# Two layers of graph attention on one core: scores, masks and contexts in tiles of 64 rows and 32 columns

## The chip, the cores and the metric

One core of one Trainium2 chip. The metric is the device time of one execution in microseconds. Engines: PE multiplies matrices (PEld is its loading of weights), ACT evaluates functions, DVE does vector arithmetic, POOL a few small steps, SP issues the transfers.

## What is computed

Eight graphs (batches) of 1,024 nodes with 128 features, each with its adjacency matrix. First layer: attention with eight heads of 16 features, masked by the adjacency; then a residual and a normalisation. Second layer: graph attention with one head; then the same.

```python
scores = jnp.einsum('bhqd,bhkd->bhqk', q, k) / jnp.sqrt(jnp.float32(d))
scores = jnp.where(mask, scores, jnp.float32(-1000000000.0))
w = jax.nn.softmax(scores, axis=-1)
ctx = jnp.einsum('bhqk,bhkd->bhqd', w, v)
x = _layernorm(x + ctx.transpose(0, 2, 1, 3).reshape(b, n, h * d) @ Wo + bo)
e = f_i[:, :, None] + f_j[:, None, :]
att = softmax(where(adj > 0, where(e >= 0, e, ALPHA * e), NEG), axis=2)
x = _layernorm(x + jnp.einsum('bij,bjo->bio', att, h))
```

## The kernel before

The first layer of a batch is cut into 64 units. `unit_at` (line 87) gives unit u its half of the queries (c: units 0 to 31, then 32 to 63), its tile of 128 keys (t) and its pair of heads (p). A unit's scores are 128 keys by two heads of 512 queries each, and fill a PSUM slot of two banks, one bank for each head. There are three slots, and `ring_plan` (line 94) hands them in turn to units and jobs; a slot is free when the holder three uses back has been read. A fourth pair of banks, `acc`, holds the contexts.

Every engine has its own queue in program order, built by a loop over batches and positions 0 to 63. At position `pos` PE scores unit `pos` (`unit`, line 432), then does the context that `context_at` (line 81) gives, then the jobs that the table `PE_AT` names for the position: the q, k and v products, cc, the transposes ctx0, ctx1, ctxT and x1T, wo, h0, h1 and fi, and the second layer's attention out0 to out7 of an earlier batch. Most jobs use the whole array, 128 rows by 128 columns; cc has 128 rows by 32 columns. ACT (`ACT_AT`), DVE (`DVE_AT`), POOL and SP have such tables too. In a table, `("acc0", 0)` is a job of the same batch and -1 one of the batch before.

- A score (line 444) is two matmuls, one for each head, of 49 rows, 128 key columns and 512 queries. The two heads lie in rows 0 to 48 and 64 to 112, so that a score is two row tiles of 64x128.
- `MASKED_BY` says how a unit is masked. For 21 of the 64 units ("m") PE adds the mask to the scores (lines 449 to 455): in even units by eight matmuls of 128x32 (line 453), in odd units by two of 128x128 (line 455). For the others DVE multiplies the weights by the mask after the exponential (`mask_unit`, line 846; L858), reading them from SBUF ("s", 42 units) or from PSUM ("d", unit 54).
- ACT takes the exponential (`exp_unit`, line 635; L645) and writes one of twelve weight buffers, which is free when the context of the unit twelve before has been summed (`reused`, line 312).
- A context (`context`, line 458; L476) takes two units at once, four heads, six positions after the first of them: four fp32 matmuls of 128 keys by 17 columns (16 features and the denominator), one to each quarter of the partitions of one bank of `acc`, 128x32 tiles. The profile counts each fp32 matmul as two instructions. Bank g belongs to heads 4g to 4g + 3.
- After the eight key tiles of a query half, ACT copies the two banks of `acc` to SBUF (`read_acc`, line 655; L661): acc0 and acc1 for the first half, acc2 and acc3 for the second. PE's first context of the next half waits for this.

Lines of other work that stand in rows: L522 and L523 are the out jobs, L540 cc, L547 and L553 v, L561 ctx0 and ctx1, L585 and L588 h0 and h1, L593 fi.

Of the kernel before, what the change touches and what calls it, by code (L numbers as in the profile page):

```python
# [24 lines left out]
UNITS = 64  # L25
PAIRED = 12

MASKED_BY = ("ssss" "sssm" "ssss" "ssss"
             "ssmm" "msms" "ssmm" "mssm"
             "sssm" "smsm" "sssm" "ssmm"  # L30
             "mssm" "ssdm" "mssm" "sssm")
# [13 lines left out]
}  # L45
ACT_AT = {
# [4 lines left out]
}  # L51
POOL_AT = {
# [10 lines left out]
}  # L63

CONTEXT_AFTER = 6
QPARTS = (0, 0, 1)
KPARTS = (0, 1, 0)
GROWN = 2.0 ** 11
# [12 lines left out]
def context_at(b, pos, batches):  # L81

    me, n = (b, pos - CONTEXT_AFTER) if pos >= CONTEXT_AFTER else (b - 1, pos + UNITS - CONTEXT_AFTER)
    return (me, n // 2) if n % 2 == 0 and 0 <= me < batches else None


def unit_at(u):

    c, n = divmod(u, UNITS // 2)
    t, p = divmod(n, 4)  # L90
    return c, t, p
# [16 lines left out]
def masked_count(b, u):  # L108

    return b * (UNITS - MASKED_BY.count("m")) + u + 1 - MASKED_BY[:u + 1].count("m")  # L110


def build_fast(nc, sems, needed, x, xT, adjT, Wq, Wk, Wv, Wo, bo, W, a, out):


# [2 lines left out]
    HD = D // H  # L118
    T = N // 128
    HALF = N // 2  # L120
    HG = 4
    NG = H // HG
    CONTEXTS = UNITS // 2
    QW = N // 4
    SCALE = 1.0 / float(HD) ** 0.5
    PAIRS = H // 2
    KROWS = len(KPARTS) * HD
    SROWS = KROWS + 1
    HW = D + 2
    VW = 32  # L130
# [12 lines left out]
    with ExitStack() as ctx:  # L143
        def sb(name, shape, dt):
            return ctx.enter_context(nc.sbuf_tensor(name, shape, dt))

        def sem(name):
            return sems.enter_context(nc.semaphore(name))
# [3 lines left out]
        acc = ctx.enter_context(nc.psum_tensor("acc", [128, N], F32))  # L152
# [4 lines left out]
        same = sb("same", [128, 128], BF16)  # L157
# [24 lines left out]
        masks = [sb(f"mask{i}", [128, T, N], BF16) for i in range(2)]  # L182
        qst = [sb(f"qst{i}", [128, PAIRS, N], F16) for i in range(2)]
        kst = [sb(f"kst{i}", [128, PAIRS, N], F16) for i in range(2)]
        vst = [sb(f"vst{i}", [128, T, H, HD + 1], F32) for i in range(2)]
# [30 lines left out]

        atts = sb("atts", [128, 4, T, QW], F32)
        turn1 = sb("turn1", [128, N], F32)
# [4 lines left out]
        ctxT = [sb(f"ctxT{g}", [128, N], F32)[:] for g in range(NG)]  # L223
        ctxn = turn1[:].rearrange("p (t d) -> p t d", t=T)
        x1T = turn1[:]
# [15 lines left out]
        taken = {j: sem(f"{j}_taken") for j in PSUM_JOBS}  # L241
        exp_done = sem("exp_done")
        masked = sem("masked")
        contexts_done = sem("contexts_done")
        acc_read = [sem(f"acc{g}_read") for g in range(NG)]

        wqk_in = sem("wqk_in")
# [7 lines left out]
        unorm_made = sem("unorm_made")  # L255
# [28 lines left out]
        def slot_of(name, me, u=0):  # L284
            return slots[slot[name, me, u]]

        def free_for(name, me, u=0):

            was = holder[name, me, u]
            if was is None:  # L290
                return exp_done, 0
            return released(*was)
# [15 lines left out]
        def weights_of(b, u):  # L308

            return weights[:, (b * UNITS + u) % PAIRED]  # L310

        def reused(b, u):

            return (b * UNITS + u - PAIRED) // 2 + 1

        block = ctx.enter_context(nc.Block())
        bo_row = bo.rearrange("(o d) -> o d", o=1)
# [111 lines left out]
        def _(pe):  # L429
            kw = dict(start=True, stop=True)  # L430

            def unit(b, u):
                c, t, p = unit_at(u)
                ps = slot_of("unit", b, u)
                cols = slice(c * HALF, (c + 1) * HALF)
                if b == 0 and u == 0:
                    pe.wait_ge(consts_made, 2)
                if u == 0:
                    pe.wait_ge(stack_in[b % 2], (b // 2 + 1) * 16 * STACK_DMAS)
                pe.wait_ge(*free_for("unit", b, u))  # L440
                by_pe = MASKED_BY[u] == "m"
                for j in range(2):
                    rows = slice(64 * j, 64 * j + SROWS)
                    mm = pe.matmul(ps[:, j * HALF:(j + 1) * HALF], kst[b % 2][rows, p, t * 128:(t + 1) * 128],  # L444
                                   qst[b % 2][rows, p, cols], start=True, stop=not by_pe)
                if by_pe:
                    pe.wait_ge(masks_made, b * T + t + 1)
                    for j in range(2):
                        to = slice(j * HALF, (j + 1) * HALF)
                        if u % 2 == 0:  # L450
                            for i in range(4):
                                rows = slice(VW * i, VW * (i + 1))
                                mm = pe.matmul(ps[rows, to], same[:, rows], masks[b % 2][:, t, cols], start=False, stop=True)  # L453
                        else:
                            mm = pe.matmul(ps[:, to], same[:], masks[b % 2][:, t, cols], start=False, stop=True)  # L455
                mm.then_inc(full["unit"], 1)

            def context(b, n):

                c, t, p = unit_at(2 * n)  # L460
                g = p // 2
                by = MASKED_BY[2 * n:2 * n + 2]
                if "m" in by:
                    pe.wait_ge(exp_done, b * UNITS + 2 * n + by.rindex("m") + 1)
                if by != "mm":
                    pe.wait_ge(masked, masked_count(b, 2 * n + 1))
                if t == 0:

                    pe.wait_ge(acc_read[g], 2 * b + c)
                    pe.wait_ge(taken["v0"], b + 1)  # L470
                    pe.wait_ge(taken["v1"], b + 1)
                    if b == 0 and c == 0 and g == 0:
                        pe.wait_ge(unorm_made, 1)
                bank = slice(g * HALF, (g + 1) * HALF)
                for i in range(HG):
                    mm = pe.matmul(acc[VW * i:VW * i + HD + 1, bank], vst[b % 2][:, t, g * HG + i],  # L476
                                   weights_of(b, 2 * n + i // 2)[:, i % 2 * HALF:i % 2 * HALF + HALF],
                                   start=(t == 0), stop=(t == T - 1))
                mm.then_inc(contexts_done, 1)

            def att_of(j, k):
# [136 lines left out]
            for b in range(-1, B + 2):  # L618
                for pos in range(UNITS):
                    if 0 <= b < B:  # L620
                        unit(b, pos)
                    if at := context_at(b, pos, B):
                        context(*at)
                    for name, me in jobs_at(PE_AT, b, pos, B):
                        job(name, me)
                        if me == 0 and name == "k":
                            fold_second_layer()
                    if b == -1 and pos == UNITS - 1:
                        pe.wait_ge(usq_made, 1)
                        pe.matmul(acc[:, 384:386], ones[:], usq[:], **kw).then_inc(unorm_mm, 1)  # L630
# [3 lines left out]
        def _(act):  # L634
            def exp_unit(b, u):
                ps = slot_of("unit", b, u)
                act.wait_ge(full["unit"], b * UNITS + u + 1)
                if MASKED_BY[u] == "d":
                    to = ps[:]
                else:  # L640
                    if b * UNITS + u >= PAIRED:

                        act.wait_ge(contexts_done, reused(b, u))
                    to = weights_of(b, u)
                act.activation(to, ps[:], ACT.Exp, scale=SCALE / GROWN ** 2).then_inc(exp_done, 1)  # L645
# [8 lines left out]

            def read_acc(b, k):
                c, g = divmod(k, 2)
                act.wait_ge(contexts_done, b * CONTEXTS + (c + 1) * CONTEXTS // 2 - 1 + g)
                act.wait_ge(taken["v1"], b + 1)

                act.wait_ge(full[f"ctx{c}"], b)  # L660
                act.activation(ctxT[g][:, c * HALF:(c + 1) * HALF], acc[:, g * HALF:(g + 1) * HALF],  # L661
                               ACT.Identity, bias=vbias[b % 2][:, g:g + 1]).then_inc(acc_read[g], 1)

            def job(name, me):
# [22 lines left out]
                elif name in ("v0", "v1"):  # L687
                    tt = slice(4 * int(name[1]), 4 * int(name[1]) + 4)
                    if me > 1:

                        act.wait_ge(contexts_done, (me - 1) * CONTEXTS)
                    ins = act.activation(vst[me % 2][:, tt, :, 0:HD],
# [1090 lines left out]
```

## Time and profile before

| what | value |
|---|---|
| median of 3 runs | 869.31 us (866.65 to 870.62) |
| the profiled execution, its own time | 870.11 us |
| its span, first to last instruction | 868.1 us |
| mean granted clock of PE | 0.97 |
| busy: PE, DVE, ACT, POOL | 780.8, 675.6, 663.8, 132.3 us |
| PE matmul instructions | 5,760 |
| scores of batch 0 begin; last exponential ends | 31.3; 799.0 us |

Busy times are those of the slowest core, here the only one. A PE matmul counts as busy until its last result is out, so a busy PE is not PE at its peak. In a timeline row stand the start in us, the length in us, the engine, the line, the operation and, where the engine was idle before, for how long and what ended that in square brackets; instructions of one line that follow each other stand in one row.

### The profile page before, as it was taken

Reading aid. Unit: us, or ns where it says so; the run is one execution under the profiler, and the core shown is the slowest. Engines: PE = TensorE matmul, PEld = TensorE weight load, DVE = VectorE, ACT = ScalarE, POOL = GpSimd, SP = SyncE. Lnnn points to the kernel's source line nnn. Section 1 sums busy time; section 2 is a strip of 40 time slices with the busy share of each in tenths; the row PEclk is TensorE's granted clock in tenths of the full one; section 3 lists DMA queues with packets and bytes.
Section 4 is the critical chain, followed back from the end, with each engine's and each line's share of the span. In section 5 each row is a group of like instructions: output and inputs, shape, how many; then the busy total and the mean of one; then the engine's idle time right before and its main releaser. Section 6 shows DMA issues by size and latency. Waiting matters only on the chain.

```text
span 868.1 us, 15485 instructions
## 1 busy us (share of the span) xinstructions
PE 780.8 (90%) x5760; PEld 332.9 (38%) x5760; DVE 675.6 (78%) x1092; ACT 663.8 (76%) x798; POOL 132.3 (15%) x93
## 2 busy tenths in 40 slices
PE   6478988989989999799989999899998999999982
PEld 4021232324622255224542256222652246322862
DVE  3366777798768987699768997799776998789484
ACT  4489998888769976898678986898777986897020
POOL 4000100030002120032001220131100320131050
PEclk9599999999999999999999999999999999999997
DMA  5545323421235123342335123351323422101001
GB/s 167 119 164 127 51 97 133 116 46 50 98 115 106 32 85 103 107 90 62 110 102 124 21 85 115 118 100 38 109 76 117 77 65 82 50 1 50 2 5 47
DMA packets 41938, 73.01 MB, mean 84 GB/s; under 512 B 3073, under 2 KB 20226, under 8 KB 41858
## 3 DMA queue, kind: packets, MB, share of 16 engines
q1 hardware_dynamic: 41858, 71.97, 30.3%
q8 instruction: 47, 0.77, 0.4%
q14 instruction: 33, 0.27, 0.1%
HBM read 55.05 MB, written 16.91 MB: 83 GB/s over the span
## 4 chain that ended last, share of the span: by engine, by line
PE 65%; ACT 12%; issue 11%; DVE 11%; POOL 0%; ACTq 0%; DVEq 0%; POOLq 0%
PE acc L476 18%; PE slot L522 12%; PE slot L444 11%; ACT weights L645 6%; PE slot L455 5%; DVE weights L858 4%; PE slot L533 3%; PE slot L453 2%; DVE atts L902 2%; PE slot L571 2%; PE slot L593 2%; DVE atts L875 2%; PE slot L561 2%; PE slot L547 2%; ACT atts L680 1%
## 5 line engine op out<-in xcount | busy, mean ns | idle before, releaser
L645 ACT ACTIVATE weights<-slot 128x1024 f32<-128x1024 f32 x504 | 489.0, 1037 | 84.7 <-PE slot L444 45.7
L858 DVE SCALAR_TENSOR_TENSOR weights<-mask,weights 128x1024 f32<-128x1024 bf16 x336 | 404.2, 1244 | 59.0 <-ACT weights L645 46.5
L476 PE MATMUL acc<-weights,vst 128*17 128x512 f32 x2048 | 272.9, 606 | 4.6 <-DVE weights L858 4.6
L444 PE MATMUL slot<-qst,kst 49*128 49x512 f16 x1024 | 187.1, 390 | 55.0 <-DVE atts L902 22.8
L444 PEld LDWEIGHTS slot<-qst,kst 49*128 49x128 f16 x1024 | 43.6, 93 | 303.9 <-ACT weights L645 145.0
L522 PEld LDWEIGHTS slot<-hst,atts 128*128 128x128 f32 x896 | 104.3, 191 | 27.1 <-issue 21.9
L522 PE MATMUL slot<-hst,atts 128*128 128x129 f32 x896 | 113.8, 280 | 0.0
L795 POOL TENSOR_TENSOR rstd<-vareps,exponent 128x4 f32<-128x4 f32 (+1 forms) x24 | 38.7, 1613 | 468.5 <-DVE vareps L929 468.5
L875 DVE SCALAR_TENSOR_TENSOR atts<-turn,hst,mask 128x1024 f32<-128x1024 f32 x64 | 80.8, 1286 | 2.5 <-ACT turn L732 2.2
L653 ACT ACTIVATE mask<-raw,cutoff 128x1024 bf16<-128x1024 int32 x64 | 73.9, 1154 | 0.0
L476 PEld LDWEIGHTS acc<-weights,vst 128*17 128x17 f32 x2048 | 39.4, 96 | 75.7 <-issue 41.3
L455 PE MATMUL slot<-mask,same 128*128 128x512 bf16 x208 | 65.5, 398 | 0.0
L814 POOL TENSOR_TENSOR x_sb<-x_sb,bo_all 128x1024 f32<-128x1024 f32 x8 | 36.9, 4613 | 187.0 <-DMA x_sb<-in_x 186.9
L902 DVE SCALAR_TENSOR_TENSOR atts<-slot,atts 128x1024 f16<-128x1024 f32 x16 | 19.6, 1224 | 40.8 <-ACT atts L680 34.1
L949 DVE RECIPROCAL rout<-slot 128x1 f32<-128x1 f32 x62 | 10.2, 165 | 46.4 <-PE slot L523 44.8
L453 PE MATMUL slot<-mask,same 128*32 128x512 bf16 x512 | 39.4, 384 | 0.6 <-ACT mask L653 0.6
L679 ACT ACTIVATE atts<-slot 128x1024 f16<-128x1024 f32 x16 | 16.5, 1030 | 21.8 <-PE slot L533 21.8
L661 ACT ACTIVATE ctxT<-acc,vbias 128x512 f32<-128x512 f32 x32 | 23.0, 718 | 6.0 <-PE acc L476 6.0
L708 ACT ACTIVATE turn<-slot 128x1024 f32<-128x1024 f32 x8 | 8.2, 1025 | 22.2 <-PE slot L577 22.2
L966 DVE TENSOR_REDUCE widest<-slot 64x1 f32<-64x1024 f32 x8 | 9.7, 1217 | 19.5 <-issue 10.7
L950 DVE SCALAR_TENSOR_TENSOR x<-slot,rout,x 128x128 f32<-128x128 f32 x62 | 21.7, 351 | 2.2
L706 ACT ACTIVATE turn<-slot 128x1024 f32<-128x1024 f32 x8 | 8.2, 1024 | 19.3 <-PE slot L567 19.3
(128 smaller groups left out, 638.2 us busy)
## 6 DMA issues: line engine op xcount, KB each, us to landing
raw<-in_adjT SPq DMA_DIRECT2D x64, 512.0 KB, 3.5
q_scratch<-atts SPq DMA_DIRECT2D x24, 256.0 KB
k_scratch<-atts SPq DMA_DIRECT2D x24, 256.0 KB
qst<-q_scratch SPq DMA_DIRECT2D x16, 384.0 KB
kst<-k_scratch SPq DMA_DIRECT2D x16, 384.0 KB
xT_sb<-in_xT SPq DMA_DIRECT2D x8, 512.0 KB, 4.6
x_sb<-in_x SPq DMA_DIRECT2D x8, 512.0 KB, 4.3
out<-x SPq DMA_DIRECT2D x16, 256.0 KB, 2.5
```

The source lines that it names most:

```text
L444: mm = pe.matmul(ps[:, j * HALF:(j + 1) * HALF], kst[b % 2][rows, p, t * 128:(t + 1) * 128], qst[b % 2][rows, p, cols], start=True, stop=n ...
L453: mm = pe.matmul(ps[rows, to], same[:, rows], masks[b % 2][:, t, cols], start=False, stop=True)
L455: mm = pe.matmul(ps[:, to], same[:], masks[b % 2][:, t, cols], start=False, stop=True)
L476: mm = pe.matmul(acc[VW * i:VW * i + HD + 1, bank], vst[b % 2][:, t, g * HG + i], weights_of(b, 2 * n + i // 2)[:, i % 2 * HALF:i % 2 * HA ...
L522: pe.matmul(to, att_of(j, k), hst[:, j, 1:D + 2], start=(j == 0), stop=False)
L645: act.activation(to, ps[:], ACT.Exp, scale=SCALE / GROWN ** 2).then_inc(exp_done, 1)
L653: act.activation(masks[b % 2][:, t], raw[m][:], ACT.Relu, bias=cutoff[:], scale=-BIG).then_inc(masks_made, 1)
L795: pool.tensor_tensor(rstd[i][:, tt], vareps[i][:, tt], exponent[:, tt], ALU.pow).then_inc(rstd_made[k], 1)
L814: pool.tensor_tensor(x_sb[:], x_sb[:], bo_all[:].unsqueeze(1).to_broadcast([128, T, D]), ALU.add).then_inc(xb_made, 1)
L858: dve.scalar_tensor_tensor(out=to.rearrange("p (j n) -> p j n", j=2), in0=masks[b % 2][:, t, c * HALF:(c + 1) * HALF].unsqueeze(1).to_broa ...
L875: dve.scalar_tensor_tensor(out=atts[:, :, j, :], in0=fi_all[:].rearrange("p (q n) -> p q n", q=4), scalar=hst[:, j, 0:1], in1=masks[b % 2] ...
L902: dve.scalar_tensor_tensor(out=parts[s][1], in0=slot_of(name, b)[:], scalar=GROWN, in1=parts[s][0], op0=ALU.mult, op1=ALU.subtract).then_i ...
```

## The change

Three kinds of PE work get one tile shape, 64 rows by 32 columns.

A score is now eight matmuls: for each of the two heads (row tile 0 or 1) four groups of 32 keys. A mask on PE is eight matmuls for every such unit, each from 64 keys to the 32 of them that it concerns: first the key half that lies in the same row tile as each head's scores, then, after a wait on a new semaphore `scored` for the unit's own scores, the two crossed ones.

A context takes four units at once, all eight heads, in two halves of eight matmuls (16 instructions): in the first half head group 0 sums keys 0 to 63 of the tile and group 1 keys 64 to 127, in the second the other way round. The first half is issued eight positions after the first of its units, the second two positions later; each half waits for the half before it to be complete. A matmul's two row tiles so never write the same bank.

ACT's reads move in the table: acc2 from position 2 to 4, beside acc3; acc0 from position 34 to 36, beside acc1. Each now waits for all contexts of its query half. Those end at position 6 of the next batch and at position 38, where they ended at 2 and 4, and at 34 and 36. The wait for a weight buffer counts halves.

```diff
-    2: [("mask1", 0), ("acc2", -1)], 4: [("acc3", -1)], 8: [("mask2", 0)], ...
+    2: [("mask1", 0)], 4: [("acc2", -1), ("acc3", -1)], 8: [("mask2", 0)], ...
-    ... 34: [("acc0", 0)], 35: [("fi", -1)], 36: [("acc1", 0)], 39: [("h1", -1)],
+    ... 35: [("fi", -1)], 36: [("acc0", 0), ("acc1", 0)], 39: [("h1", -1)],
-CONTEXT_AFTER = 6
+CONTEXT_AFTER = 8
-    return (me, n // 2) if n % 2 == 0 and 0 <= me < batches else None
+    return (me, n // 4, n % 4 // 2) if n % 2 == 0 and 0 <= me < batches else None
+    ROWS = 64
-            return (b * UNITS + u - PAIRED) // 2 + 1
+            return 2 * ((b * UNITS + u - PAIRED) // 4 + 1)
                 for j in range(2):
-                    rows = slice(64 * j, 64 * j + SROWS)
-                    mm = pe.matmul(ps[:, j * HALF:(j + 1) * HALF], kst[b % 2][rows, p, t * 128:(t + 1) * 128],
-                                   qst[b % 2][rows, p, cols], start=True, stop=not by_pe)
+                    rows = slice(ROWS * j, ROWS * j + SROWS)
+                    for i in range(4):
+                        keys = slice(t * 128 + VW * i, t * 128 + VW * (i + 1))
+                        mm = pe.matmul(ps[VW * i:VW * (i + 1), j * HALF:(j + 1) * HALF], kst[b % 2][rows, p, keys],
+                                       qst[b % 2][rows, p, cols], start=True, stop=not by_pe)
                 if by_pe:
+                    mm.then_inc(scored, 1)
                     pe.wait_ge(masks_made, b * T + t + 1)
-                    for j in range(2):
-                        to = slice(j * HALF, (j + 1) * HALF)
-                        if u % 2 == 0:
-                            for i in range(4):
-                                rows = slice(VW * i, VW * (i + 1))
-                                mm = pe.matmul(ps[rows, to], same[:, rows], masks[b % 2][:, t, cols], start=False, stop=True)
-                        else:
-                            mm = pe.matmul(ps[:, to], same[:], masks[b % 2][:, t, cols], start=False, stop=True)
+                    for j, head in ((0, 0), (1, 1), (1, 0), (0, 1)):
+                        if (j, head) == (1, 0):
+
+                            pe.wait_ge(scored, added_count(b, u))
+                        rows = slice(ROWS * j, ROWS * (j + 1))
+                        for i in (2 * j, 2 * j + 1):
+                            part = slice(VW * i, VW * (i + 1))
+                            mm = pe.matmul(ps[part, head * HALF:(head + 1) * HALF], same[rows, part],
+                                           masks[b % 2][rows, t, cols], start=False, stop=True)
-            def context(b, n):
+            def context(b, n, crossed):
...
+                c, t, _ = unit_at(4 * n)
+                if not crossed:
+                    by = MASKED_BY[4 * n:4 * n + 4]
+                    if "m" in by:
+                        pe.wait_ge(exp_done, b * UNITS + 4 * n + by.rindex("m") + 1)
+                    if by != "mmmm":
+                        pe.wait_ge(masked, masked_count(b, 4 * n + 3))
...
+                if 2 * n + crossed > 0 or b > 0:
+
+                    pe.wait_ge(contexts_done, b * CONTEXTS + 2 * n + crossed)
+                for g in range(NG):
+                    j = g ^ crossed
+                    rows = slice(ROWS * j, ROWS * (j + 1))
+                    for i in range(HG):
+                        mm = pe.matmul(acc[VW * i:VW * i + HD + 1, g * HALF:(g + 1) * HALF], vst[b % 2][rows, t, g * HG + i],
+                                       weights_of(b, 4 * n + 2 * g + i // 2)[rows, i % 2 * HALF:i % 2 * HALF + HALF],
+                                       start=(t == 0 and not crossed), stop=(t == T - 1 and crossed == 1))
                 mm.then_inc(contexts_done, 1)
-                act.wait_ge(contexts_done, b * CONTEXTS + (c + 1) * CONTEXTS // 2 - 1 + g)
+                act.wait_ge(contexts_done, b * CONTEXTS + (c + 1) * CONTEXTS // 2)
```

`added_count(b, u)` counts the units that PE has masked up to unit u of batch b.

## Rows read from the trace of the kernel before

**Rows 1.** Page, busy time and share of the span of three engines.

```profile
PE 780.8 (90%) x5760; PEld 332.9 (38%) x5760; DVE 675.6 (78%) x1092; ACT 663.8 (76%) x798; POOL 132.3 (15%) x93
```

**Rows 2.** Windows, one batch in four stretches (us, busy us by engine, clock).

```profile
405.50:445.50 40.00, 40.00 (x313) 23.70 (x312) 31.93 (x59) 28.40 (x31) 4.62 (x1) 1.00 0.31 100
445.50:467.10 21.60, 17.98 (x133) 5.16 (x134) 12.74 (x32) 17.11 (x19) 2.65 (x2) 0.92 0.31 98
467.10:487.80 20.70, 19.73 (x136) 6.10 (x128) 19.97 (x24) 20.57 (x31) 8.35 (x6) 1.00 0.50 104
487.80:505.50 17.70, 16.61 (x128) 4.21 (x129) 17.70 (x21) 15.81 (x17) 0.00 (x0) 1.00 0.16 45
```

Columns of rows 2: stretch, its length, then busy time (and instructions) of PE, PEld, DVE, ACT and POOL, the granted clock, the share of the DMA engines and GB/s.

**Rows 3.** Timeline of PE, positions 4 to 7 of the same batch.

```profile
412.68 0.39 PE L444 MATMUL slot<-qst,kst 49*128 49x512 f16 x2
413.00 1.05 PE L476 MATMUL acc<-weights,vst 128*17 128x512 f32 x8
413.99 0.61 PE L444 MATMUL slot<-qst,kst 49*128 49x512 f16 x4
414.52 1.05 PE L476 MATMUL acc<-weights,vst 128*17 128x512 f32 x8
415.50 2.05 PE L522 MATMUL slot<-hst,atts 128*128 128x129 f32 x16
...
417.55 0.39 PE L444 MATMUL slot<-qst,kst 49*128 49x512 f16 x2
```

**Rows 4.** Timeline of PE, a mask then a context; a context then cc.

```profile
441.53 0.61 PE L453 MATMUL slot<-mask,same 128*32 128x512 bf16 x8
441.97 1.03 PE L476 MATMUL acc<-weights,vst 128*17 128x512 f32 x8
...
464.07 1.05 PE L476 MATMUL acc<-weights,vst 128*17 128x512 f32 x8
464.94 0.60 PE L540 MATMUL slot<-atts,headsum 128*32 128x512 bf16 x4
```

**Rows 5.** Page, groups of PE: contexts and scores.

```profile
L476 PE MATMUL acc<-weights,vst 128*17 128x512 f32 x2048 | 272.9, 606 | 4.6 <-DVE weights L858 4.6
L444 PE MATMUL slot<-qst,kst 49*128 49x512 f16 x1024 | 187.1, 390 | 55.0 <-DVE atts L902 22.8
```

**Rows 6.** Chain that ended last, at position 62 (start us, us, what).

```profile
501.43 1.14 DVE weights L858
502.58 0.14 issue
502.71 1.05 PE acc L476 x8
```

**Rows 7.** Timeline of ACT, at positions 5 and 36.

```profile
415.04 1.97 ACT L645 ACTIVATE weights<-slot 128x1024 f32<-128x1024 f32 x2
...
475.50 1.09 ACT L645 ACTIVATE weights<-slot 128x1024 f32<-128x1024 f32 x1
476.40 0.76 ACT L661 ACTIVATE ctxT<-acc,vbias 128x512 f32<-128x512 f32 x1
476.97 2.93 ACT L645 ACTIVATE weights<-slot 128x1024 f32<-128x1024 f32 x3
```

**Rows 8.** Timeline of PE, the context at position 38.

```profile
476.72 1.05 PE L476 MATMUL acc<-weights,vst 128*17 128x512 f32 x8
```

**Rows 9.** Timeline of PE, from unit 57 to the v0 job.

```profile
498.07 0.61 PE L444 MATMUL slot<-qst,kst 49*128 49x512 f16 x4 [0.74 <-DVE weights L858]
...
501.76 0.61 PE L444 MATMUL slot<-qst,kst 49*128 49x512 f16 x4
502.71 1.05 PE L476 MATMUL acc<-weights,vst 128*17 128x512 f32 x8 [0.35 <-DVE weights L858]
503.70 1.16 PE L547 MATMUL slot<-wv,xT_sb 128*128 128x128 f32 x8
```

More of the change, by code:

```diff
@@ L110, in masked_count, with added_count @@
     return b * (UNITS - MASKED_BY.count("m")) + u + 1 - MASKED_BY[:u + 1].count("m")
+def added_count(b, u):
+    return b * MASKED_BY.count("m") + MASKED_BY[:u + 1].count("m")
 def build_fast(nc, sems, needed, x, xT, adjT, Wq, Wk, Wv, Wo, bo, W, a, out):
@@ L244, in build_fast @@
         contexts_done = sem("contexts_done")
+        scored = sem("scored")
         acc_read = [sem(f"acc{g}_read") for g in range(NG)]
@@ L456, in unit @@
-                mm.then_inc(full["unit"], 1)
-            def context(b, n):
[L460 to L478, printed above, removed]
+                    for j, head in ((0, 0), (1, 1), (1, 0), (0, 1)):
[6 more added lines that the diff above has]
+                                           masks[b % 2][rows, t, cols], start=False, stop=True)
@@ new lines, in unit @@
+                mm.then_inc(full["unit"], 1)
+            def context(b, n, crossed):
[6 more added lines that the diff above has]
+                        pe.wait_ge(masked, masked_count(b, 4 * n + 3))
+                    if t == 0:
+                        for g in range(NG):
+                            pe.wait_ge(acc_read[g], 2 * b + c)
+                        if c == 0:
+                            pe.wait_ge(taken["v0"], b + 1)
+                            pe.wait_ge(taken["v1"], b + 1)
+                            if b == 0:
+                                pe.wait_ge(unorm_made, 1)
+                if 2 * n + crossed > 0 or b > 0:
+                    pe.wait_ge(contexts_done, b * CONTEXTS + 2 * n + crossed)
+                for g in range(NG):
+                    j = g ^ crossed
[4 more added lines that the diff above has]
+                                       start=(t == 0 and not crossed), stop=(t == T - 1 and crossed == 1))
```

4 rows, old and new, of the table ACT_AT are left out of this document.

## The prediction

> **What bounds the kernel now.** I read the shares of the page first [rows 1]: PE is busy for 90% of the span, DVE 78%, ACT 76%. PE looks like the bound, but this is a mean over stages, so next come the busy times by stretch of one batch, 405.5 to 505.5 us, the fifth of eight [rows 2]. In 405.5 to 445.5 (positions 0 to 19, with the seven attention jobs) PE is busy for 40.00 of 40.00 us while DVE and ACT have room: there a microsecond off PE is a microsecond off the kernel. In 445.5 to 467.1 nobody is full and PEclk is 0.92: the batch goes q or k product, ACT copy, DVE split, next score. In 467.1 to 487.8 ACT is busy for 20.57 of 20.70 us, with DVE at 19.97 and PE at 19.73; in 487.8 to 505.5 DVE is busy for 17.70 of 17.70. So a faster PE pays in full in 40 us of 100, and hardly in the 38 us in which ACT and DVE are full.
>
> The timeline of PE shows what the change is after. A score unit S costs 0.32 us when another shape follows (412.68 to 413.00), two in a row 0.53 (413.99 to 414.52) [rows 3], so one more costs 0.215: 512 columns, and about 0.105 is what the switch of tile shape costs. A context C costs 0.87 before the cc job, which has its tile shape, and 0.99 before a score [rows 3, 4]: a switch of 0.12. The masks M of line 453 and the C behind them share a shape: 0.44 for two groups of 0.22, with no gap [rows 4]. I take 0.11 us a switch.
>
> **The change, part by part** (durations are of the profiled execution, 870.1 us; its span is 868.1).
>
> *Switches.* Written out in the order of PE's block, the program has 832 changes of tile shape before and 262 after; what is left lies around the 128x128 jobs. 570 times 0.11 is 63 us of PE. By rows 2 only what falls in a PE-bound stretch counts: in positions 0 to 19 a batch has 37 before and 21 after: 16 x 0.11 = **-1.76 us a batch**.
>
> *More instructions.* Scores go from 1,024 matmuls to 4,096 [rows 5]; context instructions double from 2,048 to 4,096 [rows 5]; masks go from 720 to 1,344 (168 masked units, 8 each). The columns that stream stay the same if eight tiles run at once. The rows show two row tiles together (the pair of an S) and four column tiles (C, line 453), never both; I take full concurrency. The starts of eight tiles are spread a little more than those of four: a C takes 0.01 us more than four times 0.215 with four tiles, and I take 0.03 with eight and their loads, paid where such a run ends at a job, about ten times in positions 0 to 19: **+0.3 us**. Bounds 0 and 0.6.
>
> Against this speaks a rule of the Trainium skill, "TensorE: Matmul & The Clock Gate", Part 3 (what overlaps): a weight load overlaps matmuls in flight only where the row group differs. By it every S, M and C would load its weights in the open, at some 0.1 us each, and the first term would be gone. The C behind line 453 has the same rows and shows no gap [rows 4]: here the trace disagrees.
>
> *The wait for `scored`.* A masked unit now stops in the middle of its mask until its own scores are complete. A score matmul lasts 390 ns [rows 5]; from the end that releases PE to its first matmul 0.14 us pass (the issue piece of the chain) [rows 6]; eight starts are spread over some 0.05. So the second half starts 0.58 us after the unit's first matmul where 0.43 (two groups of 0.215) would do: 0.15 us. Bounds: 0, if completion is seen earlier, and 0.25, if the weight load cannot be ahead either. Three such units lie in positions 0 to 19: **+0.45 us**. Queued behind this wait on PE are the next C or S; ACT waits for them.
>
> *The wait for `contexts_done`.* Between two halves lie at least two scores, 0.43 us. A half is complete 1.05 + 0.03 us after its start and seen 0.14 later, at 1.22; the next half is due at 0.87 + 0.43 = 1.30. Covered by 0.08 us: **0**; without that cover up to 0.1 each.
>
> *Accumulator reads by ACT, key tiles of the second query half* (acc2, acc3, now both at position 4). They wait for the half issued at position 6. That C now ends near 415.6 [rows 3]; some 0.5 earlier after the change. Then ACT has two reads at 0.57 (start to start) before units 5 and 6, now at 415.04 for the pair [rows 7]; the score of unit 7 needs the slot of unit 5. That gives 2.5 us from the end of C to S7, where the out4 job alone (415.50 to 417.55, [rows 3]) gives 2.0: **+0.5 us** of PE. Bounds 0 and 1.
>
> *acc0 and acc1*, from positions 34 and 36 both to 36. They wait for the C of position 38, now at 476.72 for 1.05 us [rows 8]. Unit 36 is read at 475.50 [rows 7] and, with one read less ahead, at 475.3 after; the fi product on PE keeps it from coming sooner. PE then has C36 0.87, S37 0.22, M37 0.58, S38 0.22, C38 0.87, seen 0.2 later: ACT stands idle from 476.2 to 477.4, and unit 37, now at 476.97 [rows 7], starts after two reads at 478.6: 1.6 us late. ACT and DVE have no room up to 505 [rows 2], so DVE is about 1.4 us late at the unit whose product DVE takes from PSUM (54), and the score behind it, now at 498.07 [rows 9], comes at 499.5. From there to the v0 job PE needs 5.63 us now (498.07 to 503.70, [rows 9]), with a wait of 0.41 for the mask of unit 57 (502.71 less 501.76 and 0.53) and seven switches; afterwards the half at position 62 waits for no mask: 4.58 us. So v0 is late by 1.4 - 1.05 = **+0.35 us**. Bounds: -1.05 (ACT never waits) and +1.6 (nothing is won back).
>
> *Positions 20 to 31* are chains through ACT and DVE: S22, M22, C22 to k: 1.73 us, after 1.77: **0**, bounds -0.3 and +0.2. Weight buffers: the context that frees one is still issued before the score that needs it: 0. SP's and POOL's queues keep their order: 0. DVE's work is unchanged.
>
> Sum a batch: -1.76 + 0.3 + 0.45 + 0.5 + 0.35 = -0.16, over eight -1.3 us: 868.8 for this execution, which lies 0.8 over the median of 869.3; as a median **868 us**.
>
> **Rivals.** *The gain gets through:* ACT lags PE by more than I draw, so that its reads find the contexts done. For it: the reads hardly waited before. Against: by rows 7 and 8 ACT reaches the read 1.2 us before C38 is done. Then -1.01 - 1.05 a batch, times eight -16.5: 852 us.
>
> *The reads' wait stays, slower:* place: ACT at position 36; price 1.6 us a batch; it decides if PE does not win back 1.05 us between unit 57 and v0, because DVE or ACT, both late, still hold slots. Then -1.01 + 0.5 + 1.6 = +1.1, over eight +8.8: 878 us. For it: DVE is full to 505.5. Against: the two waits of PE for DVE there [rows 9], one of which goes.
>
> *Issue becomes the bound*, or eight tiles do not run at once: 11,504 matmuls instead of 5,760. What the rows leave open is about 0.07 us each (the densest, S, M, C of rows 3 and 4, is more than that). 11,504 x 0.07 = 805 us of PE plus today's 87 idle: some 892 us, and more with less concurrency. The Trainium skill, same page, Part 2 (decode and dispatch) has a matmul cost 62 ns where the sequencer decodes it in software; by that figure two scores and a context would take 32 x 62 ns = 1.98 us where they take 1.52 now. Against it: line 453 issues eight matmuls and as many loads in one 0.44 us stretch without a gap [rows 4]. The change does do what it says: all three kinds get 64-row slices and 32-column outputs.
>
> **How the numbers follow.** Near balance, 868, own range 858 to 877: 0.45. Gain gets through, 852: 0.27. Reads' wait stays, 878: 0.18. Issue or concurrency, 890 and over: 0.10. The range 846 to 886 takes in the first three and the bounds of `scored` (0 to 0.25 for three units: -3.6 to +2.4 over eight batches) and leaves out the last. A measurement can tell about 0.5%, 4.3 us: 865.0 and 873.7. Faster: 0.12 of the first case and 0.25 of the second, 0.37. Same: 0.25, 0.02 and 0.03, 0.30. Slower: 0.08, 0.15 and 0.10, 0.33.
>
> **What would show it.** C before S at 0.87 us and S before C at 0.22; PE's busy time down by some 40 us; a masked unit's S and M taking 0.8 us; ACT idle for about a microsecond before the first read of each accumulator pair, put down to PE's line of the contexts; idle DVE near unit 40. Wrong: reads that wait for nothing, S or C that take longer than their columns, or PE still dense in positions 32 to 48.

## The result, and the profile after

| what | before | after |
|---|---|---|
| median | 869.32 us (10 runs) | 874.06 us (872.60 to 876.83, 10 runs) |
| ratio, 95% interval | | 1.0065 [1.0046, 1.0085] |
| profiled execution: own time, span | 870.11, 868.1 us | 875.27, 873.3 us |
| PE busy, mean granted clock | 780.8 us, 0.970 | 746.5 us, 0.967 |

The change costs 0.65%, a little more than the 0.5% that a measurement can tell. PE is busy for 34 us less and the kernel is 5 us longer. The page of after, its busy times and the groups that answer to [rows 1, 5]:

```profile
PE 746.5 (85%) x11504; PEld 371.9 (43%) x11504; DVE 679.1 (78%) x1092; ACT 662.8 (76%) x798; POOL 115.8 (13%) x93
...
L495 PE MATMUL acc<-weights,vst 64*17 64x512 f32 x4096 | 290.4, 603 | 1.6 <-ACT weights L664 1.1
L453 PE MATMUL slot<-qst,kst 49*32 49x512 f16 x4096 | 221.9, 393 | 79.4 <-DVE atts L921 24.5
...
L465 PE MATMUL slot<-mask,same 64*32 64x512 bf16 x1344 | 116.1, 392 | 0.6 <-ACT mask L672 0.6
...
L680 ACT ACTIVATE ctxT<-acc,vbias 128x512 f32<-128x512 f32 x32 | 20.3, 684 | 22.5 <-PE acc L495 22.5
```

The last of these groups on the page of before:

```profile
L661 ACT ACTIVATE ctxT<-acc,vbias 128x512 f32<-128x512 f32 x32 | 23.0, 718 | 6.0 <-PE acc L476 6.0
```

L453 are the scores now, L465 the masks, L495 the contexts, L680 (L661 before) ACT's reads of `acc`. These reads are the new thing: ACT stands idle 22.5 us for PE's contexts ahead of the reads, in 16 places, where it was 6.0 us in 2 places before.

The windows of after, the four stretches of the same batch between the same units as [rows 2] (same columns):

```profile
408.50:448.40 39.90, 39.06 (x525) 24.65 (x524) 30.84 (x58) 28.48 (x31) 3.97 (x1) 1.00 0.31 100
448.40:468.40 20.00, 16.10 (x281) 5.51 (x280) 12.76 (x32) 17.13 (x20) 2.66 (x2) 1.00 0.34 107
468.40:490.40 22.00, 18.39 (x318) 7.24 (x314) 19.88 (x24) 20.66 (x31) 5.77 (x6) 1.00 0.52 99
490.40:507.00 16.60, 14.74 (x308) 5.67 (x300) 16.60 (x18) 15.21 (x18) 0.00 (x0) 1.00 0.12 32
```

In the third stretch ACT does the same 20.6 us of work as before, but in 22.00 us instead of 20.70: it is no longer full. The second stretch is 1.6 us shorter than before (20.00 for 21.60), and its granted clock is 1.00 where it was 0.92; so this batch as a whole is shorter (98.5 us for 100.0), and others are longer. The timeline of ACT in after says where, at positions 4 and 36, answering to [rows 7]:

```profile
415.04 1.94 ACT L664 ACTIVATE weights<-slot 128x1024 f32<-128x1024 f32 x2
418.08 1.27 ACT L680 ACTIVATE ctxT<-acc,vbias 128x512 f32<-128x512 f32 x2 [1.10 <-PE acc L495]
...
476.64 1.02 ACT L664 ACTIVATE weights<-slot 128x1024 f32<-128x1024 f32 x1
478.68 1.27 ACT L680 ACTIVATE ctxT<-acc,vbias 128x512 f32<-128x512 f32 x2 [1.02 <-PE acc L495]
479.84 2.85 ACT L664 ACTIVATE weights<-slot 128x1024 f32<-128x1024 f32 x3
```

Unit 36 is read at 476.64, unit 37 only at 479.84, behind a wait of 1.02 us and two reads. Between these units lay 1.47 us before [rows 7] (475.50 to 476.97), now 3.20.

The timeline of PE in after: positions 4 to 6, the out6 job, a masked unit with a context behind it, and unit 57 (answering to [rows 3, 4, 9]):

```profile
415.37 0.41 PE L453 MATMUL slot<-qst,kst 49*32 49x512 f16 x8
415.60 1.04 PE L495 MATMUL acc<-weights,vst 64*17 64x512 f32 x16
416.46 0.62 PE L453 MATMUL slot<-qst,kst 49*32 49x512 f16 x16
416.89 1.04 PE L495 MATMUL acc<-weights,vst 64*17 64x512 f32 x16
417.86 2.05 PE L541 MATMUL slot<-hst,atts 128*128 128x129 f32 x16
...
424.23 1.94 PE L541 MATMUL slot<-hst,atts 128*128 128x129 f32 x15 [0.49 <-DVE turn L934]
...
444.10 0.41 PE L453 MATMUL slot<-qst,kst 49*32 49x512 f16 x8
444.32 0.67 PE L465 MATMUL slot<-mask,same 64*32 64x512 bf16 x8
444.61 1.24 PE L495 MATMUL acc<-weights,vst 64*17 64x512 f32 x16
445.48 0.59 PE L453 MATMUL slot<-qst,kst 49*32 49x512 f16 x8
...
500.61 0.62 PE L453 MATMUL slot<-qst,kst 49*32 49x512 f16 x16 [1.86 <-DVE weights L877]
...
505.20 1.05 PE L566 MATMUL slot<-wv,xT_sb 128*128 128x128 f32 x7
```

The last line is the v0 job. S before C takes 0.23 us (415.37 to 415.60), where it took 0.32; C before S 0.86 (415.60 to 416.46), where it took 0.99. Score, mask and context together take 1.38 us (444.10 to 445.48). Two new waits for DVE stand here as well: out6 waits 0.49 us, and the score behind unit 54's product 1.86 us where it was 0.74 [rows 9].

### The profile page after: what moved, and what is told of

It reads as the page before. It is cut to its first block, busy times and chain, and to the rows that moved or that the text cites. A ratio compares the mean times of both kernels' runs of the same rounds, so it can differ in the third digit from the quotient of the medians.

```text
span 873.3 us, 26949 instructions
## 1 busy us (share of the span) xinstructions
PE 746.5 (85%) x11504; PEld 371.9 (43%) x11504; DVE 679.1 (78%) x1092; ACT 662.8 (76%) x798; POOL 115.8 (13%) x93
## 4 chain that ended last, share of the span: by engine, by line
PE 52%; ACT 22%; issue 14%; DVE 10%; ACTq 1%; POOL 0%; DVEq 0%; POOLq 0%
ACT weights L664 16%; PE acc L495 13%; PE slot L541 11%; PE slot L453 9%; DVE weights L877 5%; PE slot L465 4%; PE slot L552 3%; DVE atts L921 2%; PE slot L590 2%; PE slot L612 2%; PE slot L566 2%; ACT atts L699 1%; ACT hst L742 1%; ACT mask L672 1%; PE slot L596 1%
## 5 line engine op out<-in xcount | busy, mean ns | idle before, releaser
L664 ACT ACTIVATE weights<-slot 128x1024 f32<-128x1024 f32 x504 | 484.1, 1039 | 80.0 <-PE slot L453 55.8
L495 PE MATMUL acc<-weights,vst 64*17 64x512 f32 x4096 | 290.4, 603 | 1.6 <-ACT weights L664 1.1
L453 PE MATMUL slot<-qst,kst 49*32 49x512 f16 x4096 | 221.9, 393 | 79.4 <-DVE atts L921 24.5
L453 PEld LDWEIGHTS slot<-qst,kst 49*32 49x32 f16 x4096 | 65.3, 91 | 245.9 <-ACT weights L664 91.5
L465 PE MATMUL slot<-mask,same 64*32 64x512 bf16 x1344 | 116.1, 392 | 0.6 <-ACT mask L672 0.6
L495 PEld LDWEIGHTS acc<-weights,vst 64*17 64x17 f32 x4096 | 66.7, 94 | 25.8 <-PE acc L495 4.8
L465 PEld LDWEIGHTS slot<-mask,same 64*32 64x32 bf16 x1344 | 35.0, 91 | 88.4 <-PE slot L453 64.6
L680 ACT ACTIVATE ctxT<-acc,vbias 128x512 f32<-128x512 f32 x32 | 20.3, 684 | 22.5 <-PE acc L495 22.5
L604 PE MATMUL slot<-wh,turn 128*128 128x130 f32 x128 | 18.5, 287 | 15.9 <-ACT weights L664 11.3
L604 PEld LDWEIGHTS slot<-wh,turn 128*128 128x128 f32 x128 | 15.6, 190 | 25.3 <-ACT weights L664 14.3
L727 ACT ACTIVATE turn<-slot 128x1024 f32<-128x1024 f32 x8 | 8.2, 1024 | 18.7 <-PE slot L596 18.7
```

What stands on the lines that cost most here:

```text
L453: mm = pe.matmul(ps[VW * i:VW * (i + 1), j * HALF:(j + 1) * HALF], kst[b % 2][rows, p, keys], qst[b % 2][rows, p, cols], start=True, stop= ...
L465: mm = pe.matmul(ps[part, head * HALF:(head + 1) * HALF], same[rows, part], masks[b % 2][rows, t, cols], start=False, stop=True)
L495: mm = pe.matmul(acc[VW * i:VW * i + HD + 1, g * HALF:(g + 1) * HALF], vst[b % 2][rows, t, g * HG + i], weights_of(b, 4 * n + 2 * g + i // ...
L604: mm = pe.matmul(ps[:, at:at + D + 2], x1T[:, u * 128:(u + 1) * 128], wh[:], **kw)
```

## The experiments

Two accounts were to be told apart: the tiles are cheaper, and the later contexts make ACT and then DVE late (mine, with its rival that the reads' wait stays); or the small tiles, their instructions and their waits cost what is lost. "Before" and ratios below are of the runs on the same chip as the kernel they stand beside.

**Where the reads stand.** `e1_reads38` moves the first half's reads to the position at which their last context is issued; `e2_reads38_6` does so for the second half too.

```diff
-    ... 36: [("acc0", 0), ("acc1", 0)], ...
+    ... 38: [("acc0", 0), ("acc1", 0)], ...
```

> The changed kernel with acc0 and acc1 read at position 38, where their contexts end, instead of 36. Theory A, the early reads: ACT's wait there (1.65 us a batch longer in positions 36 to 40 than before) goes, so positions 36 to 40 get 1.2 to 1.6 us shorter in every batch, ACT's idle time ahead of the read line falls from 22.5 us to about 10, and the time is 860 to 866 us, under the kernel before. Theory B, the finer tiles (twice the instructions, the wait for scored): nothing to gain here, 872 to 876. Theory C, full engines: positions 36 to 40 get shorter, but DVE, full up to position 64, gives it back there: 868 to 872.

```diff
-    2: [("mask1", 0)], 4: [("acc2", -1), ("acc3", -1)], 8: ...
+    2: [("mask1", 0)], 6: [("acc2", -1), ("acc3", -1)], 8: ...
```

> As e1, and acc2 and acc3 read at position 6 instead of 4. Theory A: positions 4 to 8, which are 0.6 to 0.7 us longer than before, lose that too; about 0.5 us a batch under e1, 856 to 862 us. Theory B: 872 to 876. Theory C: positions 0 to 20 are PE's own, so even by C this second part pays: 3 to 4 us under e1.

Measured: e1 865.46 us, ratio 0.9949 [0.9922, 0.9975], with runs from 860.3 to 871.1 us; e2 860.24 us, 0.9879 [0.9856, 0.9902]. Two numbers in a table turn a loss of 0.65% into a gain of 1.2%. The timeline of ACT in e2, at position 38:

```profile
469.36 2.85 ACT L664 ACTIVATE weights<-slot 128x1024 f32<-128x1024 f32 x3
472.09 1.27 ACT L680 ACTIVATE ctxT<-acc,vbias 128x512 f32<-128x512 f32 x2
473.23 1.05 ACT L664 ACTIVATE weights<-slot 128x1024 f32<-128x1024 f32 x1
```

Three exponentials run on, and the reads follow without a gap. In positions 36 to 39 a batch wins 1.14 us against after, and in positions 4 to 7 another 0.49.

**The move without the tiles.** `e4_before_contexts8` is the kernel before with its own tiles and contexts of two units, but with the change's positions; `e3_contexts6` is the kernel after with its contexts two positions earlier.

```diff
# e4, in before: ACT_AT as the change has it, and
# e3, in after, the other way round (8 to 6)
-CONTEXT_AFTER = 6
+CONTEXT_AFTER = 8
```

> The kernel before in its old tile shapes, with the contexts two positions later and the reads at 4 and 36 as in the change. Theory A: the early reads alone cost 1.2 to 1.6 us a batch in positions 36 to 40, and some 0.5 in 4 to 8, with no gain from the tiles: 880 to 888 us. Theory B: no slower than before, 867 to 872. Theory C: 872 to 878.

> The changed kernel with the first half of a context six positions after its first unit instead of eight, so that the last halves lie at positions 36 and 4, where the reads stand. Theory A: the wait at the reads goes as in e2, but a first half now waits for a mask of DVE only three positions back, which costs PE up to 0.5 us where DVE is behind: 860 to 870 us. Theory B: 872 to 876. Theory C: 868 to 874.

e4 took 883.15 us, 1.0145 [1.0117, 1.0173]. Its page has the group of ACT's reads so:

```profile
L661 ACT ACTIVATE ctxT<-acc,vbias 128x512 f32<-128x512 f32 x32 | 22.0, 689 | 19.3 <-PE acc L476 19.3
```

So the move alone costs 13.7 us (883.15 less 869.48), with an idle time of 19.3 us where before had 6.0. From e4 to after only the tiles and the context of four units differ: 874.06 less 883.15, -9.1 us. That settles the sign: the tiles win, the positions lose more. And e2 wins back from after 13.8 us, what the move had cost, though it leaves the contexts where after has them: the price is that of the reads. (The old tiles with later contexts and reads at 38 and 6 were not run.) The mean granted clock of the runs moves along, 0.964 in e4 for 0.970 in before, 0.966 in after for 0.971 in e2, so a part of the price is paid through the clock; how large a part no run separates.

e3 was a miss: 926.78 us, 1.0662 [1.0632, 1.0692]. Three of its waits (total us, times, longest):

```profile
PE acc L495 <- ACT weights L664: 35.6, 26, 2.1
...
PE acc L495 <- DVE weights L877: 16.3, 16, 1.5
...
PE acc L495 <- ACT ctxT L680: 12.9, 9, 1.8
```

A half sums heads of all four units, so at +6 it needs the weights of a unit scored three positions earlier, which ACT and DVE have not finished; scores queue behind it. The mean granted clock is lower as well, 0.944 for 0.970. Six positions are too few for a context of four units; with eight, the reads have to follow it.

**What the small tiles cost.** `e5_old_masks` is e2 with masks of 128x32, without the wait for `scored`; `e6_before_scores8` is before with only the scores in eight tiles.

```diff
# e5, in e2
-                    mm.then_inc(scored, 1)
-                    for j, head in ((0, 0), (1, 1), (1, 0), (0, 1)):
...
+                    for j in range(2):
+                        for i in range(4):
...
+                            mm = pe.matmul(ps[part, j * HALF:(j + 1) * HALF], same[:, part], masks[b % 2][:, t, cols],
+                                           start=False, stop=True)
```

> e2 with the masks in the old shape for every masked unit (eight matmuls of 128x32, no wait for scored); scores and contexts stay in 64x32. In e2's trace a masked unit, its mask and the context behind it take about 1.4 us, by the old rows 1.72 with two switches. Theory of the switches: 0.3 us more for each masked unit that lies where PE is full (units 7, 18, 19, and perhaps 22 to 28), 0.9 to 1.5 us a batch: 866 to 873 us against e2's 860. Theory of the wait: the wait for scored is a main cost of the change, and without it the kernel gets faster: 852 to 858.

> The kernel before with its scores alone cut into eight 64x32 matmuls; masks, contexts and positions as before, so that every switch of shape stays. If twice the matmuls cost nothing by themselves: 867 to 872, as before. If issue or the eight tiles cost something (theory B): a score of 0.25 us or more where it is 0.215, and 875 or more.

e5: 866.76 us, 6.5 us over e2 (0.9974 [0.9957, 0.9990] against before). The timeline of PE in e5, the same unit 18:

```profile
440.13 0.41 PE L453 MATMUL slot<-qst,kst 49*32 49x512 f16 x8
440.47 0.62 PE L460 MATMUL slot<-mask,same 128*32 128x512 bf16 x8
441.02 1.08 PE L490 MATMUL acc<-weights,vst 64*17 64x512 f32 x16
441.89 0.42 PE L453 MATMUL slot<-qst,kst 49*32 49x512 f16 x8
```

1.76 us from score to score against 1.38: two switches (0.34 where 0.22 would do, 0.55 where 0.44 would) come back, and the context begins 0.55 us behind the mask's first matmul where it began 0.29 us behind it. The new masks earn more than their wait costs.

e6: 873.54 us, 1.0051 [1.0031, 1.0072], between what was expected if eight matmuls are free and if they are dear. Its timeline of PE:

```profile
414.11 0.41 PE L446 MATMUL slot<-qst,kst 49*32 49x512 f16 x8
414.45 1.05 PE L478 MATMUL acc<-weights,vst 128*17 128x512 f32 x8
415.43 0.63 PE L446 MATMUL slot<-qst,kst 49*32 49x512 f16 x16
415.99 1.05 PE L478 MATMUL acc<-weights,vst 128*17 128x512 f32 x8
```

A score ahead of another shape costs 0.34 us instead of 0.32, two 0.56 instead of 0.53: about 0.02 for eight starts instead of two, whenever a switch follows. In a batch that came to 0.4 us. Eight tiles do run at once, and four times as many score instructions cost 0.5% of the time with every switch left in.

**Where PE's time then goes.** What PE saves lies beside a full DVE. `e7_more_masks_on_pe` (in e2) and its control `e8_before_more_masks` (in before) have PE mask units 52 and 60 too.

```diff
-             "mssm" "ssdm" "mssm" "sssm")
+             "mssm" "msdm" "mssm" "mssm")
```

> e2 with units 52 and 60 masked by PE instead of DVE. Theory C, DVE is full from position 48 to 64 and what PE saves there lies idle: DVE loses 2.4 us a batch there and PE has room for two masks of 0.3 us; 1 to 1.7 us a batch, 846 to 852 us. If something else ends those positions (ACT, or the chain through unit 54): 857 to 862.

> The kernel before with units 52 and 60 masked by PE, as the control of e7. There a mask on PE costs 0.44 us and one or two switches, and PE is busy for 16.6 of 17.7 us in that stretch. Theory C with the tiles as what makes the room: less gain than in e7, 862 to 869. If the room was there already in the old shapes: as much as in e7, 856 to 860.

e7: 853.60 us, 0.9818 [0.9794, 0.9841], a little above what was expected. e8: 865.71 us, 0.9969 [0.9956, 0.9982]. The same edit is worth 6.6 us behind the small tiles (6.1 with each kernel against before on its own chip) and 3.2 us in before.

**Unit 57's wait.** `e9_after_no_psum_mask` is after with unit 54 masked from SBUF as the others are, so that no slot waits for DVE's product; `e11_before_no_psum_mask` is the same in before.

```diff
-             "mssm" "ssdm" "mssm" "sssm")
+             "mssm" "sssm" "mssm" "sssm")
```

> The changed kernel with unit 54 masked by DVE in SBUF like its neighbours, so that the score of unit 57 no longer waits for DVE's product from PSUM. Theory: in the change PE stands idle for 1.85 us before unit 57 (0.74 before the change), and in some batches the granted clock falls after it; both go, positions 56 to 64 lose their extra 0.9 us where the clock fell, and the time is 868 to 872 us against 874. Rival: DVE, full there, sets the end anyway, and nothing moves: 873 to 876; or the weight buffers, which unit 54 then takes earlier, bring a new wait: over 876.

> The kernel before with unit 54 masked in SBUF, the control of e9. There PE's wait before unit 57 is 0.74 us and the clock does not fall: within 2 us of the kernel before, 867 to 871.

e9: 869.24 us, 1.0004 [0.9987, 1.0022], 4.8 us less than after. e11: 867.82 us, 0.9995 [0.9979, 1.0010]: nothing to be had in before. The timeline of PE in e9, at unit 57 of batch 3 and in the next batch (batches are counted from 0; the rows of before are of batch 4):

```profile
391.20 1.13 PE L495 MATMUL acc<-weights,vst 64*17 64x512 f32 x16
392.07 0.74 PE L453 MATMUL slot<-qst,kst 49*32 49x512 f16 x16
...
405.97 0.41 PE L453 MATMUL slot<-qst,kst 49*32 49x512 f16 x8 [0.63 <-DVE x L969]
...
410.41 0.41 PE L453 MATMUL slot<-qst,kst 49*32 49x512 f16 x8 [0.57 <-DVE x L969]
```

Unit 57 no longer waits, and positions 56 to 63 win 1.45 us in batches 2, 4 and 5, 3.0 in batches 3 and 6, 5.0 in batch 1. But in batches 3 to 7 positions 0 to 7 give back 1.5 us: DVE comes late to the results of the out jobs, and two scores wait for their slots. And the low clock, which after has behind unit 57 in batches 1, 3 and 6, is gone from there in e9 (granted clock 1.00), while positions 20 to 31 lose 1.6 us in batches 0, 2 and 4, where the clock is low now.

**All of it.** `e10_all_four` is e7 with unit 54 masked by DVE from SBUF, as in e9 (its last line of `MASKED_BY` is "mssm" four times); `e12_before_same_masks` has that line in before.

> e7 (reads at 38 and 6, units 52 and 60 masked by PE) with unit 54 masked in SBUF as in e9. If the wait at unit 57 still costs with DVE relieved: 846 to 851 us. If relieving DVE has already removed it: 852 to 856, as e7.

> The kernel before, in its old tile shapes and with its old positions, with the masking of e10 (units 52 and 60 by PE, 54 in SBUF). If the tiles make the room that e10 uses: 861 to 867 us, some 15 to 20 over e10. If the masking alone is what pays: 846 to 854, near e10.

e10: 847.34 us, 0.9753 [0.9729, 0.9778], the best version, 2.5% faster than before. e12: 865.12 us, 0.9964 [0.9949, 0.9979]. With the same masking, tiles and reads at their right positions are worth 17.8 us. The windows of e10, the same four stretches:

```profile
391.50:430.40 38.90, 38.90 (x525) 24.63 (x524) 32.09 (x59) 28.42 (x31) 3.68 (x1) 1.00 0.32 103
430.40:452.00 21.60, 17.70 (x281) 5.77 (x280) 12.76 (x32) 17.11 (x19) 2.65 (x2) 0.92 0.31 99
452.00:472.90 20.90, 18.85 (x322) 7.41 (x314) 19.85 (x24) 20.59 (x32) 7.13 (x6) 1.00 0.51 105
472.90:488.20 15.30, 15.30 (x324) 6.45 (x316) 15.30 (x17) 15.30 (x18) 0.00 (x0) 1.00 0.11 29
```

PE is full again in the first stretch, and in the last PE, DVE and ACT are full together.

## Why the prediction was wrong

The likeliest case was "near balance", 868 us; the kernel became 0.65% slower, in part by the mechanism of the second rival. The time lies in the range. Stage by stage, from the start of one unit's exponential to another's, after less before, summed over eight batches:

| stretch | forecast, us | measured, us |
|---|---|---|
| positions 0 to 19 | -4.1 | -2.3 |
| positions 20 to 31 | 0 | -5.5 |
| positions 32 to 35 | 0 | -2.0 |
| positions 36 to 63 | +2.8 | +12.1 |
| ahead of the first and behind the last exponential | 0 | +3.0 |
| span | -1.3 | +5.2 |

Of the -2.0 us in positions 32 to 35 the prediction's own drawing has 1.6 (unit 36 "at 475.3" instead of 475.50, as one read less stands ahead of it), though its sum does not list it.

*acc0 and acc1: the first half of the step was right.* "Unit 37 starts 1.6 us late": counted from the start of unit 36 it is 1.65 us in batches 1 to 7, 12.8 over all eight.

*The second half failed, and with it the forecast:* "from there to the v0 job PE needs 5.63 us now; afterwards 4.58". With the 0.2 us that DVE had in hand, 1.25 us a batch or 10.0 over eight should have come back behind position 40; it was 0.7. From unit 57's score to v0 PE does need 4.59 us in batches 0, 2, 4 and 5 (500.61 to 505.20), and in batches 2, 4 and 5 1.1 us comes back. But in batches 1, 3 and 6 PE needs 7.5, 6.1 and 6.1 us, and time is lost. (Batch 0 loses 0.4 us behind position 40 although its 4.59 us hold; that stays open.) The windows of after, from unit 57's score to v0, in batches 1, 3, 4 and 6:

```profile
195.80:203.30 7.50, 7.45 (x104) 2.54 (x104) 7.08 (x6) 4.78 (x5) 0.00 (x0) 0.58 0.00 1
398.90:405.10 6.20, 6.12 (x104) 2.35 (x104) 6.20 (x10) 4.80 (x6) 0.00 (x0) 0.72 0.28 74
500.50:505.20 4.70, 4.59 (x104) 1.55 (x105) 4.70 (x9) 4.11 (x5) 0.00 (x0) 1.00 0.05 15
702.50:708.60 6.10, 6.08 (x104) 2.36 (x104) 6.10 (x9) 4.77 (x5) 0.00 (x0) 0.72 0.26 65
```

And before, batch 3, from the same score past v0:

```profile
397.00:404.30 7.30, 6.95 (x52) 2.39 (x49) 7.30 (x13) 6.31 (x7) 0.00 (x0) 1.00 0.39 108
```

The eighth column is the granted clock: 0.58 to 0.72 in the batches that lose, which is the 1.2 GHz level for a part of the stretch (0.50 from 401 to 403 us) and 2.4 GHz for the rest; 1.00 in batch 4, and 1.00 before in batches 1, 3 and 6 too. So the term that failed is the 4.58 us: it was priced at the full clock in every batch, and the prediction has no term for the clock. What PE did before it fell is wait longer for DVE's product: 1.85 us or more ahead of unit 57, where it was 0.74. e9 bears it out: without that wait the clock there is 1.00 in every batch, and positions 56 to 63 win twice as much in batches 3 and 6 (3.0 us) as in 2, 4 and 5 (1.45). That the same wait of 1.85 us is followed by a low clock in batch 3 and a full one in batch 4 no run explains. So the rival was right in place and price (1.6 us); of its condition, that PE does not win back 1.05 us "because DVE or ACT, both late, still hold slots", the reason was another: the clock.

*Positions 20 to 31: the clock here too.* They were put at 0 and differ by 0 or by steps, -2.0 us in batch 0, -1.6 in batches 2, 4 and 6, +1.5 in batch 5. In each of these batches one of the two kernels has the clock at 1.2 GHz for a while around units 21 to 26 and the other has not; in batches 1, 3 and 7, where both have it or neither, they differ by 0.05 us or less. Batch 4 is the one shown: clock 0.92 before [rows 2] and 1.00 after, 21.60 us and 20.00. The same steps stand between e11 and before, which are alike there. So the low clock has in part changed its place. Against the batches without it, it costs 6.5 us behind unit 57 (3.5 in batch 1, 1.5 each in 3 and 6) and gives back some 5 us in positions 20 to 31. An estimate from these differences puts some 1.5 of the 5.2 us down to it. Why it falls in one place and not in the other stays open.

*Positions 0 to 19: "there a microsecond off PE is a microsecond off the kernel" failed.* PE's own terms were right in their sum, in part by luck. In batches 2 and 4 of e2, where out6 does not wait, these positions win 1.10 us; the sum without the reads' term was -1.01 (-1.76 + 0.3 + 0.45). But in it the wait for `scored` is too dear (below), and it has no term for two scores whose start-to-start time is 0.62 us where 0.44 would do (431.96 to 432.58 in after). In after they win nothing (0.09 or less in batches 2 to 6), where -0.51 was forecast; 1.5 of the 2.3 us in the table come from batch 0, which has no reads of a batch before. The reads cost 0.49 us in positions 4 to 7, as priced (0.5). What I had not looked for is the next in line, on the timeline of DVE in after:

```profile
421.97 1.21 DVE L877 SCALAR_TENSOR_TENSOR weights<-mask,weights 128x1024 f32<-128x1024 bf16 x1
423.10 0.35 DVE L933 RECIPROCAL rden<-slot 128x32 f32<-128x32 f32 x1
423.48 0.69 DVE L934 TENSOR_TENSOR turn<-slot,rden 128x512 f32<-128x512 f32 x1
```

Units 5 and 6 come late, DVE masks them late, and the division for ctx0, which frees the slot of out6, is queued behind these masks: out6 starts at 424.23, 0.49 us after it could. The waits of PE have this one six times in after and never in before; in e2, with the reads out of the way, still four times (PE arrives earlier there, which may be why); in e10, where DVE has fewer masks, never. DVE had room on the average of that stretch (32 of 40 us, [rows 2]), but not ahead of that slot.

*The wait for `scored`* was priced too high. I had the second half of a mask start 0.58 us after the unit's first matmul, 0.15 us later than without the wait; in the unit shown it starts after 0.50 us (444.10 to 444.60), 0.07 later. Nor is that time lost where a context follows. By the code both halves of a mask use the same four of the eight tiles, and the next instructions start beside them: four of the context at 444.61, 0.29 us behind the mask's first matmul, while the mask runs to 444.99, and the next four at 444.82. Score, mask and context take 1.38 us; my terms (0.22 + 0.58 + 0.87) gave 1.67. Ahead of a job it is otherwise: unit 19's score and mask take 1.03 us (445.48 to 446.51) where they took 0.77 (442.93 to 443.70).

*More instructions.* Skew: 0.02 us by e6 where I took 0.03. By the rule of the Trainium skill, "TensorE: Matmul & The Clock Gate", Part 3 (what overlaps), a weight load overlaps matmuls in flight only where the row group differs, and four of the eight loads of each kind, which share one, would lie open. The trace of after disagrees as that of before did: a context of 16 instructions takes 0.86 us start to start, four times the 0.215 of its columns. *The issue rival fell:* two scores and a context, 32 instructions, take 1.29 us (415.60 to 416.89), 40 ns each. The Trainium skill, same page, Part 2 (decode and dispatch) has 62 ns a matmul where the sequencer decodes it in software; the trace of after lies under that figure.

*The ends:* one more half of a context stands behind the last unit, and its reads wait 7.4 us at the longest (3.7 before): 1.5 us that I had not counted. The other 1.5, ahead of the first score, differs between runs whose code is alike there (the first score starts at 31.3 us in before and at 32.1 in e11, at 31.7 in e10 and at 32.8 in after), and stays open. (The first rival's sum, 869.3 less 16.5, is 852.8 us and not 852.)

## What to carry to other kernels

When a producer moves in a hand-written order, move its readers with it: an in-order engine that reaches a read two positions early waits with everything behind it, here 13.8 us, more than the cheaper tiles had won. Time saved on one engine is only had where the next engine in line is not full at that point of its queue; if it is, give the freed engine some of its work (here masks: 860.2 to 847.3 us). A wait that grows ahead of PE can cost more than its length: here the clock behind it was low in three batches of eight. And read the granted clock beside every difference of a stretch: of the 5.5 us won in positions 20 to 31 some 5 were the clock's, and so were 6.5 of the 12.1 us lost in positions 36 to 63.

## What the runs showed of the hardware

PE's tiles run more independently than I had thought, to judge by the starts in the traces. Instructions for tiles that stand idle start ahead of the end of earlier ones on other tiles, across a change of operation and of data type (bf16 masks, fp32 contexts): 0.29 us after the mask's start instead of 0.44 [rows 4]. A change of tile shape costs 0.09 to 0.13 us (0.32 to 0.23, 0.99 to 0.86), with eight tiles in flight 0.02 more. And the scores behind a longer wait found a granted clock of 0.58 to 0.72, partly 1.2 GHz, in three of eight batches.
